# A graph network's prologue: x on two other DMA queues, the turned adjacency marked during the first adjacency product, a tile's scaling placed behind the next tile's sum

### What is the reference?

```python
def reference(x, adj, w0, b0, Wh, bh, W_out, b_out):
    # layer 0: Chebyshev terms of one support, used twice (NUM_MATRICES = 5)
    x1 = einsum('ij,bjk->bik', adj, x)
    x2 = 2.0 * einsum('ij,bjk->bik', adj, x1) - x
    y = concat([x, x1, x2, x1, x2]) @ w0 + b0
    x = layernorm(x + y)                         # eps 1e-5
    # layer 1: 8 heads of graph attention, then one more over their outputs
    def gat(x, W, b):
        h = x @ W
        s = einsum('bnd,bmd->bnm', h, h) * adj
        s = where(s == 0, -1e16, s)
        return einsum('bnm,bmd->bnd', softmax(s, axis=2), h) + b
    cat = leaky_relu(concat of gat(x, Wh[h], bh[h]) over the 8 heads)
    return layernorm(x + leaky_relu(gat(cat, W_out, b_out)))
```

### Which lines change?

x's eight loads go from ScalarE's queue to SyncE's (four, behind the adjacency) and GpSimd's (four). u now lies where the graph was, so the graph is loaded a second time during the second product. GpSimd adds the high and low parts of the turned adjacency after its bias additions; VectorE marks the zeros and takes the minimum of the marked rows between the tiles of the first product, in place of the two sweeps for `lows` and `lone`; the diagonal is read while the adjacency is turned. In the loop of the second product turn_graph is gone, and the scaling of tile t-1 comes after tile t's sum. The `lone` flag is dropped.

```diff
-        u_hi = mem.at(env["turned_at"], "u_hi", [P, NT, BC], F32R)
+        u_hi = mem.at(env["graph_at"], "u_hi", [P, NT, BC], F32R)
...
 @block.sync
             for t in range(NT):
                 sp.dma_start(graph[:, t, :], adj[t * P:(t + 1) * P, :]).then_inc(s_adj[t], 16)
+            for b in range(B // 2):
+                sp.dma_start(x0[:, :, b * C:(b + 1) * C],
+                             x[b].rearrange("(t p) c -> p t c", p=P)).then_inc(s_x[b // 2], 16)
...
             for t in range(NT):
+                sp.dma_start(graph[:, t, :], adj[t * P:(t + 1) * P, :]).then_inc(s_again, 16)
                 sp.wait_ge(s_x1, t + 1)
...
+            sp.wait_ge(s_again, 16 * NT)
 @block.scalar
-            for b in range(B):
-                act.dma_start(x0[:, :, b * C:(b + 1) * C],
-                              x[b].rearrange("(t p) c -> p t c", p=P)).then_inc(s_x[b // 2], 16)
...
+            act.wait_ge(s_bad, NT)
             for t in range(NT):
                 act.wait_ge(s_u, t + 1)
...
 @block.gpsimd
+            for b in range(B // 2, B):
+                pool.dma_start(x0[:, :, b * C:(b + 1) * C],
+                               x[b].rearrange("(t p) c -> p t c", p=P)).then_inc(s_x[b // 2], 16)
             nc.gpsimd.memset(wbd[:], 0.0)
...
+            for j in range(NT):
+                pool.wait_ge(s_alo, NT)
+                nc.gpsimd.tensor_tensor(turned[:, j], adj_hi[:, j].bitcast(F32), adj_lo[:, j].bitcast(F32),
+                                        ALU.add).then_inc(s_gt, 1)
             for t in range(NT):
                 pool.wait_ge(s_sum, t + 1)
...
-                pool.wait_ge(s_gt, t + 1)
-                cols = slice(t * P, (t + 1) * P)
-                nc.gpsimd.tensor_tensor(turned[:, :, cols], turned[:, :, cols], adj_hi[:, :, cols].bitcast(F32),
-                                        ALU.add).then_inc(s_gth, 1)
 @block.vector
                 nc.vector.tensor_tensor(adj_lo[:, :, t * P:(t + 1) * P], adj_banks(t),
                                         adj_hi[:, :, t * P:(t + 1) * P].bitcast(F32), ALU.subtract).then_inc(s_alo, 1)
+                dve.wait_ge(s_adj[t], 16)
+                wait(dve, s_bad, t)
+                nc.vector.scalar_tensor_tensor(out=junk[:, 0:P], in0=graph[:, t, t * P:(t + 1) * P], scalar=1.0,
+                                               in1=ident[:], op0=ALU.mult, op1=ALU.mult,
+                                               accum_out=diag[:, t:t + 1]).then_inc(s_bad, 1)
...
             for t in range(NT):
-                nc.vector.tensor_reduce(lows[:, t:t + 1], graph[:, t, :], AX_X, ALU.min).then_inc(s_bad, 1)
...
+                dve.wait_ge(s_gt, t + 1)
+                wait(dve, s_gm, t)
+                dve.wait_ge(s_bad, NT + t)
+                nc.vector.tensor_scalar(junk[:], turned[:, t], 0.0, None, ALU.is_equal).then_inc(s_gz, 1)
+                dve.wait_ge(s_gz, t + 1)
+                nc.vector.scalar_tensor_tensor(out=turned[:, t], in0=junk[:], scalar=NEAR_ONE if t % 2 else LARGE, in1=turned[:, t],
+                                               op0=ALU.mult, op1=ALU.add).then_inc(s_gm, 1)
+                dve.wait_ge(s_gm, t + 1)
+                nc.vector.tensor_reduce(lows[:, t:t + 1], turned[:, t], AX_X, ALU.min).then_inc(s_bad, 1)
                 dve.wait_ge(s_vhi, t + 1)
...
+            def scale_rows(t):
+                dve.wait_ge(s_lp, 3 * t + 3)
+                nc.vector.tensor_tensor(rows[:, t % 2], rows[:, t % 2], spread(stat[:, t % 2, 3]), ALU.mult
+                                        ).then_inc(s_x1, 1)
             for t in range(NT):
                 k = t % 2
                 residual(t)
-                turn_graph(t)
+                if t >= 1:
+                    scale_rows(t - 1)
                 dve.wait_ge(s_lp, 3 * t + 1)
...
-                dve.wait_ge(s_lp, 3 * t + 3)
-                nc.vector.tensor_tensor(rows[:, k], rows[:, k], spread(stat[:, k, 3]), ALU.mult).then_inc(s_x1, 1)
+            scale_rows(NT - 1)
```

More of the change, by code:

```diff
@@ L74, in program @@
         mem = Memory(nc)
-        graph = mem.new("graph", [P, NT, N])
-        turned, turned_at = mem.here("graph_turned", [P, NT, N])
+        graph, graph_at = mem.here("graph", [P, NT, N])
+        turned = mem.new("graph_turned", [P, NT, N])
         w_head = mem.new("w_head", [P, H, D])
@@ L123, in prologue @@
         diag = mem.new("diag", [P, NT])
-        lone = mem.new("lone", [P, NT])
         still = mem.new("still", [P, NT])
@@ L128, in prologue @@
         seen, least, found = (flags[:, k:k + n] for k, n in ((0, H + 2), (H + 2, H + 1), (2 * H + 3, H + 4)))
-        u_hi = mem.at(env["turned_at"], "u_hi", [P, NT, BC], F32R)
-        u_lo = mem.at(env["turned_at"] + 16 * KB, "u_lo", [P, NT, BC], F32R)
+        u_hi = mem.at(env["graph_at"], "u_hi", [P, NT, BC], F32R)
+        u_lo = mem.at(env["graph_at"] + 16 * KB, "u_lo", [P, NT, BC], F32R)
         xt_parts = [xt_first, mem.at(rows_at, "xt_last", [P, 2, N])]
@@ L141, in prologue @@
         s_blank = sem("p_blank")
+        s_clean = sem("p_ident_cleared")
         s_adj = [sem(f"p_adj{t}") for t in range(NT)]
@@ L169, in prologue @@
         s_wl = sem("p_w_last")
-        s_gt = sem("p_turned_low")
-        s_gth = sem("p_turned_whole")
-        s_gz = sem("p_turned_zeros")
+        s_gt = sem("p_turned_whole")
+        s_gz = sem("p_turned_zeros_found")
+        s_gm = sem("p_turned_zeros_marked")
+        s_again = sem("p_adj_again")
         s_r = sem("p_resid")
@@ L268, in _ @@
         def _(pool):
-            nc.gpsimd.memset(ident[:], 0.0)
+            nc.gpsimd.memset(ident[:], 0.0).then_inc(s_clean, 1)
+            pool.wait_ge(s_clean, 1)
+            nc.gpsimd.affine_select(out=ident[:], in_=ident[:], compare_op=ALU.not_equal, fill=1.0, base=0,
+                                    pattern=[[-1, P]], channel_multiplier=1).then_inc(s_id, 1)
+            for b in range(B // 2, B):
+                pool.dma_start(x0[:, :, b * C:(b + 1) * C],
+                               x[b].rearrange("(t p) c -> p t c", p=P)).then_inc(s_x[b // 2], 16)
             nc.gpsimd.memset(wbd[:], 0.0)
@@ L272, in _ @@
             nc.gpsimd.memset(half[:], -0.5).then_inc(s_blank, 1)
-            pool.wait_ge(s_blank, 1)
-            nc.gpsimd.affine_select(out=ident[:], in_=ident[:], compare_op=ALU.not_equal, fill=1.0, base=0,
-                                    pattern=[[-1, P]], channel_multiplier=1).then_inc(s_id, 1)
             pool.wait_ge(s_wf, 16)
@@ L337, in _ @@
                                         adj_hi[:, :, t * P:(t + 1) * P].bitcast(F32), ALU.subtract).then_inc(s_alo, 1)
+                dve.wait_ge(s_adj[t], 16)
[3 more added lines that the diff above has]
+                                               accum_out=diag[:, t:t + 1]).then_inc(s_bad, 1)
+            for b in range(NP):
+                dve.wait_ge(s_x[b], 32)
             for t in range(NT):
@@ L405, in _ @@
                 nc.vector.tensor_reduce(still[:, t:t + 1], stat[:, k, 2], AX_X, ALU.min).then_inc(s_bad, 1)
-                dve.wait_ge(s_lp, 3 * t + 3)
-                nc.vector.tensor_tensor(rows[:, k], rows[:, k], spread(stat[:, k, 3]), ALU.mult).then_inc(s_x1, 1)
[L410 to L422, removed]
+            scale_rows(NT - 1)
+            dve.wait_ge(s_bad, 3 * NT)
+            for k, parts in enumerate((lows, diag, still)):
+                nc.vector.tensor_reduce(bad[:, k:k + 1], parts[:], AX_X, ALU.min).then_inc(s_bad, 1)
+            dve.wait_ge(s_bad, 3 * NT + 3)
+            nc.vector.tensor_scalar(bad[:, 3:4], bad[:, 0:1], 0.0, None, ALU.is_lt).then_inc(s_bad, 1)
+            nc.vector.tensor_tensor(bad[:, 4:5], bad[:, 1:2], bad[:, 2:3], ALU.min).then_inc(s_bad, 1)
+            dve.wait_ge(s_bad, 3 * NT + 5)
+            nc.vector.scalar_tensor_tensor(out=seen[:, H + 1:H + 2], in0=bad[:, 4:5], scalar=0.0, in1=bad[:, 3:4],
+                                           op0=ALU.is_le, op1=ALU.max).then_inc(s_seen, 1)
             dve.wait_ge(s_found, 1)
```

### What does the profiler show before the change?

One profiled execution on the slowest core, in us unless ns is written; L12 is line 12 of the kernel. 1 busy time (PEld: TensorE's weight loads), 2 busy tenths in 40 slices (PEclk: granted clock), 3 DMA queues, 4 the chain that ended last, 5 costly groups with the idle time before them and its releaser, 6 DMA issues.

```text
span 1809.4 us, 22558 instructions
## 1 busy us (share of the span) xinstructions
PE 1630.8 (90%) x7658; PEld 592.1 (33%) x7658; DVE 1592.5 (88%) x2161; ACT 1101.3 (61%) x1351; POOL 1500.0 (83%) x715
## 2 busy tenths in 40 slices
PE   3897379999999999999999999999999999998873
PEld 3785123333333333333333333333333332232210
DVE  2557699999999999999999999999999999889864
ACT  2200036767677777777677676677767766665564
POOL 0204259999999999999999999999999999887874
PEclk9998699999999999999999999999999999999986
DMA  7001101111111111111111111111111112233211
GB/s 167 1 7 29 24 24 42 37 48 48 42 37 36 54 48 36 37 54 42 42 42 42 45 45 42 42 37 42 55 42 37 43 39 65 57 83 89 60 48 47
DMA packets 90055, 83.94 MB, mean 46 GB/s; under 512 B 62578, under 2 KB 65202, under 8 KB 89940
## 3 DMA queue, kind: packets, MB, share of 16 engines
q1 hardware_dynamic: 78548, 79.14, 14.5%
q10 hardware_dynamic: 11392, 3.34, 1.1%
HBM read 75.24 MB, written 7.21 MB: 46 GB/s over the span
## 4 chain that ended last, share of the span: by engine, by line
PE 22%; DVE 18%; POOL 16%; issue 16%; DMA 12%; ACT 4%; SPq 1%; POOLq 0%; DVEq 0%
POOL ring L1068 13%; DVE junk L1185 12%; PE scores L820 8%; PE mixed L847 7%; DMA recip_scratch<-recip 4%; DMA recip_b<-recip_scratch 4%; DMA max_b<-max_scratch 3%; POOL mixed_n L1076 3%; DVE ring L1189 3%; PE scores L827 2%; ACT ring L962 2%; PE small L805 1%; PE extra L882 1%; DMA max_scratch<-max_rows 1%; ACT acted L1010 1%
## 5 line engine op out<-in xcount | busy, mean ns | idle before, releaser
L1068 POOL TENSOR_TENSOR ring<-ring,max_b 128x1024 f32<-128x1024 f32 x576 | 1350.4, 2379 | 56.8 <-DMA max_b<-max_scratch 54.0
L1185 DVE CUSTOM_DVE_ANT_0 junk<-scores,graph 128x1024 bf16<-128x1024 f32 x576 | 700.9, 1217 | 51.7 <-PE scores L820 48.3
L1189 DVE SCALAR_TENSOR_TENSOR ring<-scores,graph_turned 128x1024 f32<-128x1024 f32 x576 | 702.6, 1220 | 0.0
L820 PE MATMUL scores<-x_turned,y 64*128 64x512 f32 x2304 | 625.7, 628 | 28.8 <-DVE ring L1189 27.7
L847 PE MATMUL mixed<-ring,x_rows 128*64 128x512 f32 x2304 | 552.9, 599 | 16.1 <-ACT ring L962 16.0
L957 ACT ACTIVATE ring<-ring 128x1024 f32<-128x1024 f32 x288 | 304.2, 1056 | 225.8 <-POOL ring L1068 223.9
L820 PEld LDWEIGHTS scores<-x_turned,y 64*128 64x128 f32 x2304 | 183.9, 185 | 423.1 <-issue 216.4
L965 ACT ACTIVATE ring<-ring 128x1024 f32<-128x1024 f32 x288 | 300.7, 1044 | 0.0
L962 ACT ACTIVATE ring<-ring 128x1024 f32<-128x1024 f32 x288 | 300.0, 1042 | 0.0
L847 PEld LDWEIGHTS mixed<-ring,x_rows 128*64 128x64 f32 x2304 | 161.4, 138 | 247.8 <-issue 152.4
L827 PE MATMUL scores<-mask,far 128*64 128x512 fp8e4 x1152 | 181.0, 394 | 0.0
(11 more groups left out here) (133 smaller groups left out, 916.7 us busy)
## 6 DMA issues: line engine op xcount, KB each, us to landing
max_b<-max_scratch SPq DMA_DIRECT2D x72, 512.0 KB, 3.7
recip_b<-recip_scratch SPq DMA_DIRECT2D x144, 128.0 KB, 2.9
graph<-in_adj SPq DMA_DIRECT2D x8, 512.0 KB, 8.9
y<-h_scratch SPq DMA_DIRECT2D x32, 128.0 KB, 4.6
x<-in_x ACTq DMA_DIRECT2D x8, 256.0 KB, 5.3
x_scratch<-rows SPq DMA_DIRECT2D x8, 256.0 KB, 2.6
x_rows<-x_scratch SPq DMA_DIRECT2D x16, 128.0 KB, 2.5
sum_scratch<-mixed_s SPq DMA_DIRECT2D x128, 2.0 KB
```

The lines of the kernel that those rows point to most:

```text
L820: last = nc.tensor.matmul(scores[:, g % 2, half(a)], y[part(a), j % 2, t * P:(t + 1) * P], x_turned[part(a), n % 2], start=True, stop=(t % ...
L1068: nc.gpsimd.tensor_tensor(place(g), place(g), max_b[:, j % 2], ALU.subtract).then_inc(s_sub, 1)
L1185: nc.vector.tensor_tensor_reduce(out=junk[:], in0=scores[:, g % 2], in1=graph[:, t], scale=1.0, scalar=LOWEST, op0=ALU.mult, op1=ALU.max, ...
L1189: nc.vector.scalar_tensor_tensor(out=place(g), in0=scores[:, g % 2], scalar=TINY, in1=turned[:, t], op0=ALU.add, op1=ALU.mult).then_inc(s_ ...
```

### How long did it take before?

| | |
|---|---|
| median of 3 runs | 1809.13 us |
| profiled execution: time, span | 1811.19 us, 1809.4 us |
| TensorE busy | 1630.8 us (90%) |
| VectorE busy | 1592.5 us (88%) |
| GpSimd busy | 1500.0 us (83%) |
| ScalarE busy | 1101.3 us (61%) |
| first product starts, second product starts | 67.74 us, 121.31 us |
| last scaling of the prologue starts (L407) | 205.20 us |
| 128x512 addition on VectorE (L378) | 0.68 us |
| graph load, 512 KB, issue to landing, median | 8.9 us |
| x1 store, 256 KB, issue to landing, median | 2.6 us |

### What was expected?

TensorE, VectorE and GpSimd handing work to each other fill most of the span, the attention untouched; two earlier waits count. 12 (start) + 34 (second product) - 2 (marking) = 44 off 1809, or 1764 us; 1755 to 1776 in 8 of 10.

### Faster or slower?

Change in run time: -1.7%.

The changed kernel has a median of 1780.34 us (four runs, 1765.05 to 1784.97) beside 1808.81 us for the kernel before: a ratio of 0.9832, interval 0.9807 to 0.9857. It is faster by 28.5 us, and its time lies above the forecast's range.

| stage, us | before | after | difference |
|---|---|---|---|
| start to the first product | 67.74 | 65.94 | -1.80 |
| first product (to the first matmul of the second) | 53.57 | 65.22 | +11.65 |
| second product, to the end of the last scaling | 86.71 | 50.63 | -36.08 |
| flags, to the attention's first matmul | 6.14 | 6.49 | +0.35 |
| attention | 1595.24 | 1594.92 | -0.32 |

What follows compares the result with a forecast made beforehand.

Steps and rivals of the forecast that it cites:

- The second product: Second adjacency product: VectorE's round falls from 10.10 us to TensorE's pace, 5 to 5.5; stretch 52 instead of 86.7, 34 off.
- The start: Before the first product: with x issued elsewhere, ScalarE copies at once; about 12 us off, counted as 10 to 12.
- The marking in the first product: First product: GpSimd's eight additions may hold up VectorE and the low parts TensorE needs; 0 to 5 us given back.
- The reload of the adjacency: Second product: loading the adjacency again fits beside the stores; no cost in the sum.
- the strongest way to a slower kernel: Second product: x1 stores queue behind 512 KB reloads, tiles take some 14 us; 1830 us; slower in all given 0.02.

### Why was the prediction right in its main term and wrong in its size?

The kernel became 28.5 us faster (1808.81 to 1780.34 us) because the loop of the second adjacency product lost the turning of the graph and the wait for the scaling: from the first matmul of that product to the last scaling it took 86.71 us before and 50.63 after, 36.1 less. The forecast was 44 us off, to 1764 us (1755 to 1776). Two steps earlier in the prologue missed: the start, from which 12 us were expected, gave 1.8, and the first product, where 2 us were to be lost, lost 11.65.

**The second product: right.** Forecast was that VectorE's round of 10.10 us would fall to TensorE's 5.46 and that 34 us would go; the round became 5.44 us and 36.1 went. With the scaling alone put back into the tile's own round, the round was 6.44 us and the stretch 57.32: so 29.4 us are the turning's, and 6.7 the scaling's once the turning is gone. VectorE's scaling itself fell from 2.82 to 0.68 us once no addition of GpSimd ran beside it, and TensorE, no longer interrupted, had a granted clock of 0.98 there instead of 0.81.

**The start: wrong.** The step that failed is "with x issued elsewhere, ScalarE can copy at once ...: about 12 us off". ScalarE did come free earlier (its first copy ran at 20.66 us instead of 30.08), and TensorE's wait for it fell from 13.49 to 1.17 us, but the first product started only 1.8 us earlier. ScalarE was the last of several bounds; behind it stood the landing of w_head and of x, and the change itself made both later. w_head, at 18.45 before, was there at 22.81, because half of x now ran beside it on GpSimd's queue: with those loads held until w_head had landed it came at 18.91 instead of 23.02. And the half of x that is needed first was put behind 4 MB of adjacency and reached TensorE at 33.84, after a wait of 4.96 us; with the halves exchanged that wait went and the first product started at 62.69 instead of 65.94. In the balance, 12.32 us of waiting for ScalarE were saved, 4.36 went to w_head's later landing and 4.96 to the wait for x; that leaves 3.0, and 1.2 of these were lost before the first product began. Giving ScalarE nothing but w_head to wait for changed little (62.41 us against 63.46, both with the halves exchanged and the additions paced). The Trainium skill's page "DMA: Bandwidth & Descriptors", section "Queues, rings and completion order", says that a DMA engine takes turns between the queues that have work for it; these runs agree: w_head is served 4.1 us faster (18.91 against 23.02) when one of the three queues is empty.

The forecast spoke of the bytes ("half of x now behind the 4 MB of adjacency") and took off at most 2 us for them in the range and none in the sum, although w_head's landing was in its rows and could have been followed to a second queue.

**The marking in the first product: its danger named, its size missed.** Forecast were 0 to 5 us, counted as 2; it was 11.65. GpSimd's eight additions of 2.4 us run one after the other, and VectorE's first marking, 0.68 us by itself, took 17.04 us: it got through only when all eight were done. The low part of v's first tile stood behind it in VectorE's order, so TensorE stood 9.12 us and then ran part of its matmuls at the lower clock, another 2.53. With each addition made to wait for the tile before, the marking took 0.69 us, TensorE did not wait, and the kernel took 1767.11 us. The forecast gave no working for its 0 to 5 us; the one meeting of the two engines in its rows was a scaling of 2.82 us beside a single addition of 2.34, and here one marking met the whole run.

The Trainium skill's page "SBUF — State Buffer", section "Who interferes with whom", says that GpSimd and VectorE contend for one port pair when VectorE's operation runs in a mode that uses two ports, or has two SBUF inputs while GpSimd's operation reads SBUF, and that the loser blocks for the whole instruction. The trace agrees that it blocks, and the measurement goes further than one instruction: 17.04 us spans seven additions. That it is the port pair which holds the marking is not shown here; shown is that the hold goes with the run of additions and ends when that run is paced.

**The reload and the sum.** The reload of the adjacency beside the stores cost nothing: the stores landed after 2.8 us (median; 2.6 before), and each round waited for TensorE, not for a buffer. So the strongest way to a slower kernel, 1830 us through late stores, did not occur. With the measured terms, 1.80 at the start, less 11.65, plus 36.08, the sum is 26.2 us instead of 44 (and 44 off 1809 is 1765, not the 1764 that was written). With both losses mended (halves exchanged, additions paced) the kernel took 1764.43 us. That this is the forecast's figure is a coincidence, as the split differs: 4.3 us came at the start, where 12 were expected, the first product lost nothing, where 2 were counted, and of the profiled execution's gain 3.5 us lie in the attention, which no edit touched.

What stays open is the attention: the same code took 1581.9 to 1595.2 us in the profiled executions, and nothing here shows why. It is enough to move a single run across several of these steps.

### What carries over to other kernels?

When a wait is taken away, look up when the next input of the same instruction lands, and whether the change itself makes it later: loads moved to another queue are still the same bytes, and the order in which they are needed has to be the order on each queue. When GpSimd work moves beside VectorE work, count the whole run of GpSimd operations that stand ready, not one of them, against VectorE's first operation, and see what stands behind that; a wait that paces GpSimd can be the cure. An operation that leaves a loop is worth its time in the loop's round, down to the next engine's pace.

### What had not been expected of the hardware

- One VectorE operation of 0.68 us was held for 17.04 us, through seven further GpSimd additions that stood ready, and ended 0.55 us after the last. Paced, it took 0.69 us.
- A 128x128 product of VectorE with two SBUF inputs, 0.28 us by itself, took 1.35 us beside one GpSimd subtraction of 2.38 us, and ended 0.15 us after it. In three other runs it began earlier in that subtraction and took 2.22 to 2.46 us.
- After a wait of 9.12 us TensorE resumed at the lower of its two levels (0.80 us for a matmul of 0.39), and the first product spent 2.53 us more on its matmuls than before (56.10 against 53.57), at a granted clock of 0.90 instead of 0.97.
